# A feed-forward pipeline with the first matmul two tiles ahead of the second

**Profiler page.** The page is one execution under the profiler, slowest core; times in us unless marked ns, Lnnn a source line. Parts: engine busy times, 40 slices in busy tenths (PEclk is TensorE's granted clock), DMA queues, the critical chain, the costliest instruction groups (busy, mean ns, idle before and its releaser), DMA issues.

```text
span 1472.9 us, 19938 instructions; the slowest of 8 cores (1465.1 to 1472.9 us)
## 1 busy us (share of the span) xinstructions
PE 1316.8 (89%) x6113; PEld 571.1 (39%) x6148; DVE 1073.3 (73%) x1603; ACT 777.2 (53%) x1122; POOL 134.9 (9%) x232
## 2 busy tenths in 40 slices
PE   2899989998977999899999899999999999899974
PEld 1344444444422443344434334334344343344431
DVE  3865677657636888777888777888777888878871
ACT  4488788877634444554444554444554444554431
POOL 3130122101200000000000000000000000000000
PEclk9999999999988999999999999999999999999997
DMA  9797499646755444556544566444566444543323
GB/s 281 248 298 260 130 298 305 211 129 200 229 97 171 94 87 87 99 107 121 109 87 87 103 111 124 97 88 87 109 111 126 90 87 87 110 80 72 59 51 64
DMA packets 253401, 198.49 MB, mean 135 GB/s; under 512 B 211824, under 2 KB 220016, under 8 KB 253040
## 3 DMA queue, kind: packets, MB, share of 16 engines
q0 software_dynamic: 32384, 118.51, 29.2%
q1 hardware_dynamic: 220912, 78.71, 27.0%
HBM read 105.96 MB, written 41.94 MB: 100 GB/s over the span
## 4 chain that ended last, share of the span: by engine, by line
DVE 30%; DVEq 15%; ACT 12%; issue 8%; PE 4%; DMA 1%; ACTq 0%; POOL 0%; SPq 0%; POOLq 0%
DVE u L724 9%; DVE ta L726 9%; DVEq L709 9%; ACT u L785 7%; DVEq L180 3%; ACT h L770 3%; ACT u L778 3%; DVE u L181 3%; DVE tl L183 2%; PE p L833 2%; DVE ta L720 1%; PE pp L820 1%; DVE ta L722 1%; DMA qx2f<-qx 1%; DVE ta L706 0%
## 5 line engine op out<-in xcount | busy, mean ns | idle before, releaser
L833 PE MATMUL p<-w2f,qx2f 128*128 128x512 fp8e4 x2048 | 459.7, 386 | 75.2 <-DMA qx2f<-qx 75.2
L820 PE MATMUL pp<-w1t,xf 128*128 128x512 fp8e4 x2048 | 466.4, 381 | 0.0
L612 PE MATMUL pa<-xrf,wqt 128*128 128x512 bf16 x1501 | 342.0, 385 | 9.0 <-ACT xrf L493 3.0
L833 PEld LDWEIGHTS p<-w2f,qx2f 128*128 128x128 bf16 x2048 | 201.2, 99 | 333.1 <-issue 105.4
L770 ACT ACTIVATE h<-pp,st_d 128x1024 bf16<-128x1024 f32 x128 | 140.8, 1100 | 324.4 <-PE pp L820 324.2
L820 PEld LDWEIGHTS pp<-w1t,xf 128*128 128x128 bf16 x2048 | 190.3, 98 | 242.4 <-issue 32.0
L785 ACT ACTIVATE u<-u,cst,st_s 128x1024 f32<-128x1024 f32 x128 | 148.4, 1230 | 167.0 <-DVEq L732 166.9
L612 PEld LDWEIGHTS pa<-xrf,wqt 128*128 128x128 bf16 x1536 | 150.8, 99 | 188.4 <-issue 19.5
L778 ACT ACTIVATE u<-h 128x1024 f32<-128x1024 bf16 x128 | 135.3, 1057 | 19.2 <-ACT h L770 1.3
L724 DVE SCALAR_TENSOR_TENSOR u<-u,ta,bl 128x4096 f32<-128x4096 f32 x32 | 143.5, 4484 | 2.4
L437 DVE TENSOR_TENSOR_SCAN ks<-af,state,pa 128x512 f32<-128x512 f32 x64 | 81.8, 1277 | 85.6 <-ACT af L548 42.5
(11 more groups left out here) (112 smaller groups left out, 900.8 us busy)
## 6 DMA issues: line engine op xcount, KB each, us to landing
wst<-w POOLq DMA_DIRECT2D x44, 512.0 KB, 6.3
xb<-x SPq DMA_DIRECT2D x36, 512.0 KB, 7.4
w2f<-w POOLq DMA_DIRECT2D x32, 512.0 KB, 11.7
out<-xb POOLq DMA_DIRECT2D x32, 512.0 KB, 4.8
out<-outf POOLq DMA_DIRECT2D x32, 512.0 KB, 7.8
xb<-x POOLq DMA_DIRECT2D x28, 512.0 KB, 5.7
at_scr<-atb SPq DMA_DIRECT2D x16, 512.0 KB, 5.1
u<-w POOLq DMA_DIRECT2D x14, 512.0 KB, 7.1
```

The source lines that it names most:

```text
L612: mm = t.matmul(PS[3 * (s % 2) + q][:, :], WQT[:, 3 * j + q, c, :], XRF[:, i % 2, c, :], start=(c == 0), stop=(c == 7))
L820: mm = t.matmul(o[h], XF1[:, r, k, :], W1T[:, k, 1024 * c + 512 * h:1024 * c + 512 * (h + 1)], start=False, stop=(k == 7))
L833: mm = t.matmul(P2[:, 512 * h:512 * (h + 1)], QX2F[:, r, k, :], W2T[:, k, 512 * h:512 * (h + 1)], start=(k == 0), stop=(k == 31))
```

**Timings so far.**

| what | value |
|---|---|
| time, median of 3 runs | 1474.36 us |
| profiled execution: its time / span of its slowest core | 1474.47 us / 1472.9 us |
| TensorE (PE) matmuls busy | 1316.8 us, 89% of the span |
| VectorE (DVE) busy | 1073.3 us, 73% |
| ScalarE (ACT) busy | 777.2 us, 53% |
| TensorE idle ahead of `second`, waiting for the DMA of the transposed codes | 75.2 us, 29 times |
| of that between 480 and 1420 us | 49.4 us, 27 times |
| VectorE busy from 900 to 932.4 us | 26.00 of 32.40 us |
| ScalarE busy from 900 to 932.4 us | 14.96 of 32.40 us |
| granted TensorE clock from 900 to 932.4 us | 1.00 |

**Computes.**

```python
def bitlinear(x, w, b):            # activations to 8-bit codes per row, weights to -1, 0, 1
    dqx = act_quant_fake(x)        # scale = 127 / max|row|; round, clip, divide by scale
    dqw = weight_quant_fake(w)     # scale = 1 / mean|w|; round, clip to [-1, 1]
    return jnp.einsum('btd,hd->bth', dqx, dqw) + b

def ffn(x, ...):                   # D = 1024, H = 4096
    h = layernorm(x, ln1_g, ln1_b)
    h = bitlinear(h, w1, b1)       # 1024 -> 4096
    h = gelu(h)
    h = layernorm(h, ln2_g, ln2_b)
    return bitlinear(h, w2, b2)    # 4096 -> 1024

xn = layernorm(x)                  # x: (8, 4096, 1024) float32
out = x + gated_scan(xn) + ffn(xn)
```

**Modification.** TensorE runs `first` two tiles ahead of `second`. It gives the bias of two chunks in four matmuls in a row, one to each group of 32 rows, in place of two matmuls ahead of each chunk. ScalarE does all four gelus and squares of a tile ahead of the roundings of the tile before; the squares go to a small scratch `SQJ`, and `U2` has one buffer in place of two. VectorE computes the first layer norm three tiles ahead, and its codes two tiles ahead, inside `ln2`. `second` of tile 30 accumulates in `PP[0]`, so that `second` of tile 31 needn't wait for `finish` of tile 30; the last two tiles have an order of their own. The issue order of the SP queue follows.

```diff
+            U2 = S("u2", [128, H], F32)
+            SQJ = S("sqj", [128, 2, D], BF16)
...
     # SP queue
-                for n in range(NTL):
...
-                    if n + 2 < NTL:
-                        sp_xf(sync, n + 2)
-                    if n >= 1:
+                load_at(0)
+                sp_xf(sync, 2)
+                for n in range(NTL):
+                    sp_qx2(n)
+                    if 1 <= n < NTL - 2:
                         load_at(n)
+                    if n + 3 < NTL:
+                        sp_xf(sync, n + 3)
+                load_at(NTL - 2)
+                load_at(NTL - 1)
...
     # VectorE, in ln2, behind the first pass over H
+                    if n >= 1 and n + 2 < NTL:
+                        ln1_quant(v, n + 2)
...
+                    P = PP[0] if n == NTL - 2 else P2
...
-                for n in range(NTL):
+                ln1_scales(v, 2)
+                ln1_quant(v, 2)
+                for n in range(NTL - 2):
                     ln2(n)
                     if n >= 1:
                         finish(n - 1)
                     quant2(n)
-                    if n + 2 < NTL:
-                        ln1_scales(v, n + 2)
-                        ln1_quant(v, n + 2)
+                    if n + 3 < NTL:
+                        ln1_scales(v, n + 3)
+                ln2(NTL - 2)
+                quant2(NTL - 2)
+                ln2(NTL - 1)
+                finish(NTL - 3)
+                quant2(NTL - 1)
+                finish(NTL - 2)
                 finish(NTL - 1)
...
     # ScalarE
+                act_r1(sc, 2)
                 for n in range(NTL):
                     gelu(n, 0)
                     square(n, 0)
+                    gelu(n, 1)
+                    square(n, 1)
+                    if 2 <= n < NTL - 1:
+                        act_r1(sc, n + 1)
+                    gelu(n, 2)
+                    square(n, 2)
+                    gelu(n, 3)
+                    square(n, 3)
                     if n >= 1:
                         for c in range(4):
                             round2(n - 1, c)
-                    gelu(n, 1)
-                    square(n, 1)
-                    gelu(n, 2)
-                    square(n, 2)
-                    if 1 <= n < NTL - 1:
-                        act_r1(sc, n + 1)
-                    gelu(n, 3)
-                    square(n, 3)
...
     # TensorE, first(n)
-                        if g >= 3:
-                            t.wait_ge(s_gel, g - 2)
-                        o = [PP[g % 3][:, 0:512], PP[g % 3][:, 512:1024]]
-                        for h in range(2):
-                            p, q = 32 * ((2 * c + h) % 4), 512 * ((2 * c + h) // 4)
-                            t.matmul(o[h], XF1[p:p + 1, r, 8, :], B1R[p:p + 1, q:q + 512],
-                                     start=True, stop=False)
+                        o = [PP[(g + h // 2) % 3][:, 512 * (h % 2):512 * (h % 2 + 1)] for h in range(4)]
+                        if c % 2 == 0:
+                            if g >= 2:
+                                t.wait_ge(s_gel, g - 1)
+                            for h in range(4):
+                                q = 512 * (c // 2)
+                                t.matmul(o[h], XF1[32 * h:32 * h + 1, r, 8, :], B1R[32 * h:32 * h + 1, q:q + 512],
+                                         start=True, stop=False)
...
     # TensorE, second(n)
-                    if n >= 1:
+                    P = PP[0] if n == NTL - 2 else P2
+                    if n == NTL - 2:
+                        t.wait_ge(s_gel, 4 * NTL)
+                    elif n == NTL - 1:
+                        t.wait_ge(s_of, n - 1)
+                    elif n >= 1:
                         t.wait_ge(s_of, n)
...
                 first(0)
+                first(1)
                 for n in range(NTL):
-                    if n + 1 < NTL:
-                        first(n + 1)
+                    if n + 2 < NTL:
+                        first(n + 2)
                     second(n)
```

More of the change, by code:

```diff
@@ L621, in build_program @@
             H1 = S("h1", [128, 2, H], BF16)
-            U2 = S("u2", [128, 2, H], F32)
+            U2 = S("u2", [128, H], F32)
+            SQJ = S("sqj", [128, 2, D], BF16)
             G2 = S("g2", [128, H], BF16)
@@ L631, in build_program @@
             ST_S2 = S("st_s2", [128, 2], F32)
-            ST_D2 = S("st_d2", [128, 2], F32)
+            ST_D2 = S("st_d2", [128, 4], F32)
             PP = [stB.enter_context(nc.psum_tensor(f"pp{b}", [128, 1024], F32)) for b in range(3)]
@@ L677, in load_at, with sp_qx2 @@
                     sync.dma_start_transpose(ATL[:, :], at_h[:, 128 * n:128 * (n + 1)]).then_inc(s_atl, 16)
-                load_at(0)
-                for n in range(NTL):
+                def sp_qx2(n):
                     for c in range(4):
@@ L706, in ln2 @@
                     v.scalar_tensor_tensor(TA[:, 4:5], TA[:, 2:3], TA[:, 2:3], TA[:, 3:4], A.mult, A.subtract)
-                    v.scalar_tensor_tensor(U2[:, r, :], H1[:, r, :], TA[:, 2:3], G2[:, :],
+                    v.scalar_tensor_tensor(U2[:, :], H1[:, r, :], TA[:, 2:3], G2[:, :],
                                            A.subtract, A.mult).then_inc(s_h1f, 1)
                     v.drain()
+                    if n >= 1 and n + 2 < NTL:
+                        ln1_quant(v, n + 2)
                     v.tensor_scalar(TA[:, 5:6], TA[:, 4:5], -1.0, 0.0, A.mult, A.max)
@@ L723, in ln2 @@
                     v.drain()
-                    v.scalar_tensor_tensor(U2[:, r, :], U2[:, r, :], TA[:, 9:10], BL2[:, :], A.mult, A.add)
+                    v.scalar_tensor_tensor(U2[:, :], U2[:, :], TA[:, 9:10], BL2[:, :], A.mult, A.add)
                     v.drain()
-                    v.reduce_max(TA[:, 11:12], U2[:, r, :], axis=AX, apply_absolute_value=True)
+                    v.reduce_max(TA[:, 11:12], U2[:, :], axis=AX, apply_absolute_value=True)
                     v.drain()
@@ L730, in ln2 @@
                     v.reciprocal(ST_S2[:, r:r + 1], TA[:, 12:13])
-                    v.tensor_scalar(ST_D2[:, r:r + 1], TA[:, 12:13], SW[:, 3:4], None, A.mult)
+                    v.tensor_scalar(ST_D2[:, n % 4:n % 4 + 1], TA[:, 12:13], SW[:, 3:4], None, A.mult)
                     v.drain().then_inc(s_vsc, 1)
@@ L739, in quant2 @@
                             v.wait_ge(s_qt[c], 16 * n)
-                        v.tensor_scalar(QX2[:, 1024 * c:1024 * (c + 1)], U2[:, r, 1024 * c:1024 * (c + 1)],
+                        v.tensor_scalar(QX2[:, 1024 * c:1024 * (c + 1)], U2[:, 1024 * c:1024 * (c + 1)],
                                         -MAGIC, None, A.add).then_inc(s_q2, 1)
@@ L748, in finish @@
                         v.wait_ge(s_acc[r], 16 * (n // 2))
-                    v.scalar_tensor_tensor(OUTF[:, r, :], P2[:, :], ST_D2[:, r:r + 1], ATL[:, :],
+                    P = PP[0] if n == NTL - 2 else P2
+                    v.scalar_tensor_tensor(OUTF[:, r, :], P[:, :], ST_D2[:, n % 4:n % 4 + 1], ATL[:, :],
                                            A.mult, A.add).then_inc(s_of, 1)
-                for n in range(NTL):
+                ln1_scales(v, 2)
+                ln1_quant(v, 2)
+                for n in range(NTL - 2):
                     ln2(n)
@@ L774, in square @@
                     r = n % 2
[L775 to L778, removed]
+                    o = 4 * n + c
+                    sc.wait_ge(s_gel, o + 1)
+                    if o >= 2:
+                        sc.wait_ge(s_sq, o - 1)
+                    sc.activation(SQJ[:, o % 2, :], H1[:, r, 1024 * c:1024 * (c + 1)], ACT.Square,
                                   accum_out=GT[:, r, 1, c:c + 1]).then_inc(s_sq, 1)
@@ L782, in round2 @@
                     r = n % 2
-                    u = U2[:, r, 1024 * c:1024 * (c + 1)]
+                    u = U2[:, 1024 * c:1024 * (c + 1)]
                     sc.wait_ge(s_vsc, n + 1)
                     sc.activation(u, u, ACT.Identity, bias=CST[:, 0:1], scale=ST_S2[:, r:r + 1]).then_inc(s_r2, 1)
+                act_r1(sc, 2)
                 for n in range(NTL):
@@ L832, in second @@
                             for h in range(2):
-                                mm = t.matmul(P2[:, 512 * h:512 * (h + 1)], QX2F[:, r, k, :],
+                                mm = t.matmul(P[:, 512 * h:512 * (h + 1)], QX2F[:, r, k, :],
                                               W2T[:, k, 512 * h:512 * (h + 1)],
```

**Effect.** The kernel now needs 5.1% less time.

The changed kernel takes 1404.07 us (median of 4 runs, 1400.67 to 1407.13); the ratio to the kernel before is 0.9493, 95% interval 0.9413 to 0.9574. The ratio leaves out disturbed executions; in the 13 later runs of the kernel before its median was 1474.43 us. The profiled execution took 1406.61 us, and the span of its slowest core is 1405.1 us.

What follows compares the result with a forecast made beforehand. The prediction took TensorE, at 29.4 us a turn, to become the bound. Savings of 49.4 + 8.5 + 11.7 + 4 = 74 us, and 8 us for the bias, led to 1392 us, range 1381 to 1410.

Steps and rivals of the forecast that it cites:

- the old loop: Feed-forward turns: roundings, gelus and second layer norm delay the codes; cutting this leaves the codes some 15 us to spare.
- the new bound: Feed-forward turns: TensorE at 29.4 us becomes the bound, VectorE's own turn staying under it at about 27.5 us.
- The bias in fours: Bias matmuls of first: 0 to 0.66 us a tile saved, counted as 0.25 us, 8 us in all.
- the first wait: TensorE's wait at the first tile: shrinks from 10.07 us to about 1.5 us because first(2) fills it.
- the last wait: TensorE's wait at the last tile: shrinks from 15.75 to about 4 us, second(30) running while VectorE does tile 31.
- The rival that I named: VectorE's chain grows by 4.5 us, turn back at 32 us, about 1450 us; chance of within 2%: 0.05.
- 49.4 of waits: TensorE's waits in the turns, apart from the first and last tile: 49.4 us, expected gone.
- the slow first `second`: Seconds behind the first and last waits ran 16.78 and 15.90 us for 13.9; together about 4 us returned.

**Why the prediction was right, and where it wasn't.**

The forecast was 1392 us, 1381 to 1410; the kernel took 1404.07 us. Direction and mechanism held in the turns (a turn is one `first` and one `second`, from one `second` to the next); two terms of the sum were wrong by more than 10 us, in opposite directions, and a third by 6 us.

**The main cause: the old loop is cut, and TensorE is busy nearly without a break.** I had argued that the roundings of one tile, three gelus of the next and its second layer norm form a loop of ScalarE and VectorE, longer than TensorE's own work, and that a lead of two tiles with the gelus ahead of the roundings takes it off TensorE. The turn fell from 31.50 to 28.93 us on the slowest cores, 74.5 us over 29 turns, and the wait ahead of the second matmul, 2.1 to 2.6 us in the turns that I read, is gone from nearly all. I had TensorE as the new bound, with VectorE's turn at 27.5 us well under it. That is only half right: TensorE's own work is 28.49 us a turn, but VectorE's turn, with the roundings that it waits for, is 28.61 us and in some turns 29.0 us. On the five cores with few late transposes it is VectorE that holds the turn from about the tenth tile on (28.67 us in the mean of all turns on core 3), while TensorE is busy for 99.5% of the time; the two engines are level. The new order needs both of its halves. With the old order of the gelus put back and the lead kept, the kernel took 1541.98 us and a turn 33.2 us. With the lead cut to one tile and the new order of the gelus kept, it took 2017.84 us, of which a part is VectorE's wait for a rounding that the new order also moved. The place of the first layer norm and the single buffer of `U2` were not varied by themselves.

**The bias in fours: right in kind, sized too low.** I counted 0.25 us a tile and allowed up to 0.66 us. The rows show the upper bound: four take 0.32 us, as long as two did. With pairs put back the turn is 29.33 us instead of 28.67, so the fours are worth about 0.7 us a turn, 19 us over 29 turns (0.66 us a tile), where I had 8 us. The Trainium skill, TensorEngine Tiling (Array Packing), section Tiling Modes, says that tiles of the array operate independently, so that different tiles can run weight loads and matmuls in parallel. The trace agrees: four one-row matmuls in four groups of 32 rows take as long as two, 0.32 and 0.33 us, where four full matmuls of 512 columns in a row take 0.87 us (64 take 13.9 us).

**The same saving was worth nothing before.** With the bias in fours alone in the old kernel, the bias matmuls fell from 49.8 to 25.5 us and the time did not move (ratio 0.9986, 0.9963 to 1.0009). The waits for the transposed codes grew from 75.2 to 89.6 us and the second matmul from 459.7 to 472.4 us. So the loop held the old kernel's turn, and not TensorE's work.

**The step that failed: the opening.** The prediction said that the first wait shrinks from 10.07 us to about 1.5 us, because the `first` of tile 2 fills it. I followed TensorE's order there and didn't ask what now stands at the head of the other two engines. The diff moves the first layer norm of tile 2 to VectorE's head, behind a wait for the second layer norm's weights (23.5 us idle), and its rounding to ScalarE's head, ahead of the first gelu. TensorE stopped for 17.03 us after two chunks, as the next two needed an accumulator back and no gelu ran, and for 4.27 us more ahead of the last half of tile 2, whose gelu stands behind the roundings of tile 0. The opening became 14.9 us longer instead of 8.5 us shorter. With that wait moved behind the first layer norm of tile 2, the kernel took 1381.1 us, 23 us less: this is where the missing gain went, and 4.30 us of the opening's wait remain even then.

**The tail: smaller than forecast.** I expected the last wait to shrink to about 4 us; it is 11.4 us, with 1.3 us ahead of the `second` before it. I had counted on VectorE doing tile 31 while `second` of tile 30 runs, with little left over; but VectorE's turn is as long as TensorE's, so it enters the tail with no lead. TensorE has two seconds of 14 us to do ahead of the last one, while VectorE needs two layer norms of 17.4 us, each with 5.5 us of rounding and codes behind it. The accumulators of its own for tile 30 play little part: with `second` of tile 30 put back into the common ones, the stretch from the last `first` to the last `second` is 56.6 us instead of 55.8 (means of the eight cores).

**The rival that I named** (VectorE's turn grows by 4.5 us to 32 us, by waits for `finish` and for the rounding of the first layer norm) came in small part. The turn is 28.61 us, 1.1 us over my 27.5 us and 0.1 us over TensorE's work. But neither wait makes it so: `finish` fits into the time in which VectorE waits for the roundings of the second layer norm anyway, and in the turns read the codes of the first layer norm follow without a wait for their rounding.

**Why near all the same.** The opening cost about 23 us more than I had, the tail about 6 us, and the last `second` still ran slow, 15.95 us, which is 2 us more. Against that, the turns gave 74.5 us where I had about 60 (49.4 of waits, 8 of bias, 3 for the slow first `second`). The bias gave 11 us more. The end of the waits gave more than their own length, since some seconds behind them had run 15.66 us instead of 13.97 us; by an estimate this is about 10 us (29 turns of 31.50 us, less TensorE's own 29.33 us with pairs, less the waits and the first `second`). The late transposes took 8.7 us back. The sum came within 12 us of the forecast because errors cancelled, and that the time lies inside the range is in part luck: with the opening's wait moved, the kernel took 1381.1 us, 11 us under the forecast.

**What to carry to other kernels.**

A step that is moved ahead in each engine's program takes its waits to the head with it: for every engine, read what now stands in front of the first instruction that another engine is waiting for, the opening and the tail apart from the steady turn. A saving on one engine is worth what the turn's bound says: the bias in fours gave nothing while a loop of two other engines held the turn, and 0.7 us a turn once that loop was cut. Then work out the own turn of every engine again, with the waits inside it: here two lay 0.1 us apart, so by these rows a further saving on TensorE alone would buy next to nothing (no run shows it). A lead of tiles and the order within the other engines belong together; each without the other made this kernel slower than it was before.

**What the runs showed that I had not expected.**

- The transposes of the second matmul's codes land later after the change, at a median of 7.0 us from issue on core 1 against 3.3 us before. The lead hides most of it; on the profile's slowest core 8.7 us of waits for them remained in the turns. The cores with most of these waits are the slowest ones, and the time is that of the slowest core: cores 1, 7 and 6, with 8.7, 10.1 and 5.3 us of them, have the longest spans (1405.1, 1401.7 and 1396.0 us), and the others, with about 1 us or less, take 1390.5 to 1394.8 us. The cause is open. One candidate stands in the traces: the store of a finished tile, 512 KB, is now issued together with the transposes (at 1080.61 and 1080.68 us on core 3), where before it came behind them (974.01 after 968.19 us); no run varied it.
- Waits cost more than their length. Behind the wait of 11.40 us ahead of the last `second` the granted clock was 0.50 from 1375.9 to 1378.0 us, 0.52 from there to 1380.0 us and 1.00 after that, and this `second` took 15.95 us instead of 13.98. With `first` only one tile ahead, and waits of about 18 us a turn, the granted clock was 0.82 between 500 and 1900 us, and a `second` behind such a wait took 15.34 us. The Trainium skill, TensorE: Matmul & The Clock Gate, section Part 1: The HAM clock gate, names two levels of the clock, 1.2 and 2.4 GHz, the lower after idle time. The trace agrees: 0.50 is the lower of the two, and it stands behind a wait.
